# Layer norms of three graph stages done block by block inside each stage's last pass

### What does this kernel compute?

```python
x = _layernorm(x + graph_conv_twice(x))      # agg = segment_sum(x[src], dst); agg @ w_rel + x @ w_root + b
x = _layernorm(x + _L1_gnn_ref(x))           # 5 rounds: h = 0.2 * segment_sum(w * h[row], col) + 0.8 * x
x = _layernorm(x + _L2_gnn_ref(x))           # 10 rounds: f = 0.9 * segment_sum(f[src] * weight, dst) + 0.1 * x
x = _layernorm(x + _L3_gnn_ref(x))           # gated messages, per edge, gathered and added up

def _layernorm(x, axis=-1, eps=1e-05):
    m = jnp.mean(x, axis=axis, keepdims=True)
    v = jnp.var(x, axis=axis, keepdims=True)
    return (x - m) / jnp.sqrt(v + eps)
```

### Which lines change?

The layer norm takes a range of tiles, and each stage's last pass calls it for the 7 tiles of each block, with what followed the norm, and signals that block. ScalarE takes its square root per block. The square root of the degrees is taken before conv2's pass. The norms of the fourth stage stay whole. In conv2 the split of the features into three bf16 parts is also done per block.

```diff
             def one_pass(p, parity, kind, last, beside):          # ScalarE
...
                         act.copy(ST[0:D1, h * HALF:(h + 1) * HALF], part[h][0:D1, 0:HALF]).then_inc(s_evA, 1)
+                    if last:
+                        sqrt(var[:, ds(j * BT, BT)], j + (norm_turn(kind) + 1))
...
-            def layernorm(to):
+            def layernorm(to, tiles, turn):                       # VectorE
+                n = BT if tiles is not ALL else TILES
+                bt = lambda t: t[:, tiles].unsqueeze(2).to_broadcast([P, n, D])
+                T, B_, small_, scl_, mean_, var_, fin_ = (t[:, tiles] for t in (TMP, B, small, scl, mean, var, fin))
+                st.done(v.tensor_reduce(mean_, T, AX, ALU.add))
+                st.done(v.tensor_scalar(mean_, mean_, 1.0 / D, None, ALU.mult))
+                st.done(v.tensor_tensor(T, T, bt(mean), ALU.subtract))
+                st.done(v.tensor_reduce(small_, T, AX, ALU.max, apply_absolute_value=True))
+                st.done(v.tensor_scalar(small_, small_, SMALL, None, ALU.is_le))
+                st.done(v.tensor_scalar(scl_, small_, SHRINK, None, ALU.add))
+                st.done(v.tensor_tensor(B_, T, bt(scl), ALU.mult))
+                st.done(v.tensor_tensor(B_, B_, B_, ALU.mult))
+                st.done(v.tensor_reduce(var_, B_, AX, ALU.add))
+                st.done(v.scalar_tensor_tensor(fin_, var_, 2.0 ** 128 * SHRINK ** 2, small_, ALU.is_lt, ALU.max))
+                st.done(v.tensor_tensor(fin_, fin_, scl_, ALU.mult))
+                st.done(v.tensor_scalar(small_, small_, EPS, None, ALU.mult))
+                v.scalar_tensor_tensor(var_, var_, 1.0 / D, small_, ALU.mult, ALU.add).then_inc(s_var, 1)
+                v.wait_ge(s_sd, turn)
+                settle(v, 2)
+                st.done(v.reciprocal(var_, var_))
+                st.done(v.tensor_tensor(var_, var_, fin_, ALU.mult))
+                st.done(v.tensor_tensor(to, T, bt(var), ALU.mult))
...
                     elif kind == "conv2":
                         v.tensor_tensor(TMP[:, tiles, :], jv[:, :, 0:D], B[:, tiles, :], ALU.add).then_inc(s_joinrd, 1)
+                        v.wait_ge(s_joinrd, b + 2)
+                        layernorm(X[:, tiles, :], tiles, j + (norm_turn(kind) + 1))
+                        st.done(v.tensor_tensor(fn[:, tiles, 0:D], X[:, tiles, :], dinv[:, tiles].unsqueeze(2).to_broadcast([P, BT, D]), ALU.mult))
+                        st.done(v.tensor_scalar(B[:, tiles, :], fn[:, tiles, 0:D], A_L1, None, ALU.mult))
+                        if_fits(lambda: split(0, tiles), SPLIT_STEPS)
+                        v.sem_inc(s_f, 1)
...
                         if not last:
                             if_fits(lambda: split(1 - parity, tiles), SPLIT_STEPS)
-                            v.sem_inc(s_f, 1)
+                        else:
+                            st.done(v.tensor_tensor(TMP[:, tiles, :], fn[:, tiles, 0:D], sqd[:, tiles].unsqueeze(2).to_broadcast([P, BT, D]), ALU.mult))
+                            st.done(v.tensor_tensor(TMP[:, tiles, :], TMP[:, tiles, :], X[:, tiles, :], ALU.add))
+                            layernorm(X[:, tiles, :], tiles, j + (norm_turn(kind) + 1))
+                            settle(v, 2)
+                            v.tensor_copy(fn[:, tiles, 0:D], X[:, tiles, :])
+                            st.done(v.tensor_scalar(B[:, tiles, :], X[:, tiles, :], A_L2, None, ALU.mult))
+                        v.sem_inc(s_f, 1)
...
+                        else:                                     # l2
+                            st.done(v.tensor_tensor(TMP[:, tiles, :], fn[:, tiles, 0:D], X[:, tiles, :], ALU.add))
+                            layernorm(X[:, tiles, :], tiles, j + (norm_turn(kind) + 1))
+                            v.tensor_tensor(TMP[:, tiles, :], X[:, tiles, :], mvec[:, tiles].unsqueeze(2).to_broadcast([P, BT, D]), ALU.mult).then_inc(s_h, 1)
...
-                if kind == "conv2":
-                    layernorm(X[:, :, :])
...
-                    st.done(v.tensor_tensor(feats(fn), X[:, :, :], bc(dinv), ALU.mult))
-                    st.done(v.tensor_scalar(B[:, :, :], feats(fn), A_L1, None, ALU.mult))
-                    if_fits(lambda: split(0, slice(0, TILES)), SPLIT_STEPS)
-                elif kind == "l1":
...
-                    layernorm(X[:, :, :])
...
-                else:
...
-                    layernorm(X[:, :, :])
...
-                v.sem_inc(s_f, BLOCKS)
+                if last:
+                    v.wait_ge(s_joinrd, (p_ + 1) * BLOCKS + 1)
...
-            sp.wait_ge(s_h, 1)
+            sp.wait_ge(s_h, BLOCKS)
             sp.dma_start(hv_d[:, 0:D].rearrange("(t p) d -> p t d", p=P), TMP[:, :, :]).then_inc(s_hd, 16)
```

More of the change, by code:

```diff
@@ L518, in per_block, with norm_turn @@
             steps = {"conv1": 7 * 2, "conv2": 2 * 4, "l1": 4, "l2": 0}[kind]
+            if last:
+                steps += {"conv2": NORM_STEPS + 2 + SPLIT_STEPS, "l1": NORM_STEPS + 3, "l2": NORM_STEPS + 1}[kind]
             return (0 if kind != "l1" else 2 if last else 2 + SPLIT_STEPS) + (0 if beside is None else BG_GRP) + steps
+        NORM_STEPS = 15
+        def norm_turn(kind):
+            return {"conv2": 1, "l1": 1 + BLOCKS, "l2": 1 + 2 * BLOCKS}[kind]
+        LAST_NORMS = 1 + 3 * BLOCKS
         def in_bf16(kind):
@@ L945, in _, with sqrt @@
             root.n = 0
[L947 to L951, removed]
+            def sqrt(a, turn):
+                act.wait_ge(s_var, turn)
+                act.activation(a, a, ACT.Sqrt).then_inc(s_sd, 1)
             def one_pass(p, parity, kind, last, beside):
@@ L986, in _ @@
                     root()
-                if last:
-                    sqrt(var)
-                if kind == "conv2":
-                    sqrt(sqd)
+                    sqrt(sqd[:, :], 1)
             with act.Fori(0, UNITS // 2) as i:
@@ L1000, in _ @@
                     act.copy(LANE_T[u], pair[0][:, :]).then_inc(s_lane_t, 1)
-            sqrt(var)
-            sqrt(var)
+            sqrt(var[:, :], LAST_NORMS + 1)
+            sqrt(var[:, :], LAST_NORMS + 2)
         @block.tensor
@@ L1613, in place_some @@
+            ALL = slice(0, TILES)
             def place_some(p, kind, j):
@@ L1668, in one_pass @@
                             if_fits(lambda: split(1 - parity, tiles), SPLIT_STEPS)
-                            v.sem_inc(s_f, 1)
+                        else:
[6 more added lines that the diff above has]
+                        v.sem_inc(s_f, 1)
                     else:
                         v.scalar_tensor_tensor(fn[:, tiles, 0:D], jv[:, :, 0:D], 1.0 - A_L2, B[:, tiles, :], ALU.mult, ALU.add).then_inc(s_joinrd, 1)
+                        v.wait_ge(s_joinrd, b + 2)
                         if not last:
-                            v.wait_ge(s_joinrd, b + 2)
                             v.sem_inc(s_f, 1)
+                        else:
+                            st.done(v.tensor_tensor(TMP[:, tiles, :], fn[:, tiles, 0:D], X[:, tiles, :], ALU.add))
+                            layernorm(X[:, tiles, :], tiles, j + (norm_turn(kind) + 1))
+                            v.tensor_tensor(TMP[:, tiles, :], X[:, tiles, :], mvec[:, tiles].unsqueeze(2).to_broadcast([P, BT, D]), ALU.mult).then_inc(s_h, 1)
             def if_fits(body, steps):
@@ L1711, in _ @@
                     v.sem_inc(s_split, 1)
+                    st.done(v.tensor_scalar(sqd[:, :], deg[:, :], 1.0, None, ALU.add))
+                    st.done(v.reciprocal(dinv[:, :], sqd[:, :]))
+                    v.tensor_scalar(acoef[:, :], dinv[:, :], 1.0 - A_L1, None, ALU.mult).then_inc(s_var, 1)
+                    v.wait_ge(s_sd, 1)
+                    st.done(v.reciprocal(dinv[:, :], sqd[:, :]))
                 if p_ == FIRST_L2:
@@ L1724, in _ @@
                         one_pass(p_ + 1 + 2 * i, 1 - par, kind, False, None if beside is None else beside + 1 + 2 * i)
-                fn = Fb[1 - par]
                 if p_ == 0:
@@ L1729, in _ @@
                     sum_up()
[L1730 to L1733, removed]
-                    layernorm(X[:, :, :])
[L1736 to L1740, removed]
-                    st.done(v.tensor_tensor(feats(fn), X[:, :, :], bc(dinv), ALU.mult))
-                    st.done(v.tensor_scalar(B[:, :, :], feats(fn), A_L1, None, ALU.mult))
-                    if_fits(lambda: split(0, slice(0, TILES)), SPLIT_STEPS)
-                elif kind == "l1":
-                    st.done(v.tensor_tensor(TMP[:, :, :], feats(fn), bc(sqd), ALU.mult))
-                    st.done(v.tensor_tensor(TMP[:, :, :], TMP[:, :, :], X[:, :, :], ALU.add))
-                    layernorm(X[:, :, :])
-                    v.tensor_copy(feats(fn), X[:, :, :])
-                    st.done(v.tensor_scalar(B[:, :, :], X[:, :, :], A_L2, None, ALU.mult))
-                else:
-                    st.done(v.tensor_tensor(TMP[:, :, :], feats(fn), X[:, :, :], ALU.add))
-                    layernorm(X[:, :, :])
```

(9 more changed lines are left out.)

### Where does the old version spend its time?

How to read it: one execution, slowest core, us unless ns; L and a number is a source line. 1 busy time by engine, 2 the same in 40 slices (tenths; PEclk the granted TensorE clock), 3 DMA queues, 4 the chain that set the end, 5 groups by cost and what they waited for, 6 DMA issues and landing times.

```text
span 10429.5 us, 152581 instructions
## 1 busy us (share of the span) xinstructions
PE 8326.1 (80%) x49971; PEld 4286.7 (41%) x49971; DVE 4394.5 (42%) x10073; ACT 2422.1 (23%) x5988; POOL 4760.7 (46%) x3525
## 2 busy tenths in 40 slices
PE   3999999968899997999999999998888455555553
PEld 2444444435455552333333333333323344444443
DVE  5999999965543432000000000000000355555555
ACT  1567889930000001111101110000000111111111
POOL 5988888400000003555445554540000477777774
PEclk7999999978999998999999999999999655555555
DMA  1134345567899998999999999999999533333334
GB/s 32 56 130 186 149 161 214 235 189 261 305 365 366 362 355 301 389 390 390 385 389 389 390 385 388 389 395 410 410 410 410 138 63 62 63 62 63 62 63 41
DMA packets 1499979, 2660.43 MB, mean 255 GB/s; under 512 B 567637, under 2 KB 949749, under 8 KB 1478583
## 3 DMA queue, kind: packets, MB, share of 16 engines
q1 hardware_dynamic: 1380535, 2467.16, 64.6%
q0 software_dynamic: 111680, 114.40, 5.6%
q10 hardware_dynamic: 7536, 76.01, 1.8%
HBM read 2330.11 MB, written 359.04 MB: 258 GB/s over the span
## 4 chain that ended last, share of the span: by engine, by line
SPq 37%; DVE 21%; PE 16%; POOL 16%; issue 8%; DMA 1%; POOLq 0%; ACT 0%; DVEq 0%
SPq L635 28%; POOL slots L770 15%; PE ps L1162 14%; DVE B L1401 12%; SPq L624 8%; DVE F L1399 6%; POOL work L770 1%; PE ps L1172 1%; DMA slots<-W_d 0%; PE ps L1112 0%; DVE ST L1650 0%; DMA slots<-hv_d,JS 0%; DMA slots<-coef_d 0%; SPq L541 0%; PE ps L1107 0%
## 5 line engine op out<-in xcount | busy, mean ns | idle before, releaser
L1162 PE MATMUL ps<-slots,F 128*49 128x448 f32 x13720 | 3197.9, 561 | 321.7 <-DMA slots<-W_d 321.2
L821 POOL DMA_INDIRECT coef_d<-work,IS x1568 | 1518.5, 968 | 3527.9 <-DVE work L1641 3075.7
L770 POOL DMA_INDIRECT slots<-hv_d,JS x1664 | 1623.5, 976 | 1710.4 <-DVE JS L1763 1204.1
L1162 PEld LDWEIGHTS ps<-slots,F 128*49 128x49 f32 x13720 | 1004.9, 127 | 2241.6 <-issue 2216.1
L1073 PE MATMUL ps<-F,B 128*128 128x392 bf16 x7374 | 1655.1, 330 | 23.4 <-ACT B L908 21.6
L770 POOL DMA_INDIRECT slots<-rec_d,slots x160 | 1515.0, 9469 | 232.5 <-PE ps L1057 188.3
L1401 DVE SCALAR_TENSOR_TENSOR B<-side,slots 128x384 bf16<-128x384 bf16 x2458 | 1509.1, 614 | 0.0
L1162 PE MATMUL ps<-slots 128*49 128x448 bf16 x14406 | 1389.0, 354 | 62.7 <-DVEq L1755 41.5
L1248 PE MATMUL ps<-slots 128*128 128x49 f32 x3328 | 758.2, 415 | 776.8 <-DVE slots L1787 776.8
L1650 DVE COPY ST<-ps 49x448 f32<-49x448 f32 x238 | 149.3, 627 | 2423.9 <-PE ps L1162 2416.7
L1248 PEld LDWEIGHTS ps<-slots 128*128 128x128 f32 x3328 | 725.6, 330 | 820.3 <-issue 820.3
(11 more groups left out here) (279 smaller groups left out, 5961.3 us busy)
## 6 DMA issues: line engine op xcount, KB each, us to landing
slots<-W_d SPq DMA_DIRECT2D x980, 1568.0 KB, 18.9
slots<-Cb_d SPq DMA_DIRECT2D x686, 784.0 KB, 6.7
W_d<-slots SPq DMA_DIRECT2D x56, 2744.0 KB, 8.6
Cb_d<-slots SPq DMA_DIRECT2D x56, 1372.0 KB, 12.3
coef_d<-TMP ACTq DMA_DIRECT2D x8, 5355.0 KB, 16.3
slots<-coef_d SPq DMA_DIRECT2D x208, 204.0 KB
work<-ea_d SPq DMA_DIRECT2D x196, 160.0 KB, 15.0
ea_d<-in_edge_attr ACTq DMA_DIRECT2D x25, 1250.0 KB, 6.6
```

The source lines that it names most:

```text
L770: return g.indirect_dma_start(out=to, out_offset=None, in_=table, in_offset=bass.IndirectOffsetOnAxis(ap=index, axis=0))
L821: g.indirect_dma_start(out=coef_d[:, :], out_offset=bass.IndirectOffsetOnAxis(ap=IS[q][:, c:c + 1], axis=0), in_=CO[:, q, c, :], in_offset ...
L1162: ins = nc.tensor.matmul(part[h][o:o + D1, 0:HALF].rearrange("p (u n) -> p u n", u=UPH), FP[parity][:, m % 3, t, 0:D1] if bf16 else Fb[par ...
```

### How fast was the old version?

| | |
|---|---|
| median of three runs | 10429.68 us |
| the profiled execution: its own time | 10431.26 us |
| its span in the trace | 10429.5 us |
| TensorE busy | 8326.1 us (80%) |
| VectorE busy | 4394.5 us (42%) |
| ScalarE busy | 2422.1 us (23%) |
| GpSimd busy | 4760.7 us (46%) |
| DMA, mean over the span | 255 GB/s |
| mean granted TensorE clock | 0.857 |

### What happened to the run time?

The edit saved 0.61% of the run time.

| | before | after |
|---|---|---|
| median | 10430.78 us (4 runs, 10427.88 to 10432.15) | 10366.56 us (4 runs, 10362.56 to 10370.32) |
| ratio, 95% interval | | 0.9939 (0.9922 to 0.9956) |
| span of the profiled execution | 10429.5 us | 10366.1 us |
| TensorE busy | 8326.1 us | 8329.1 us |
| VectorE busy | 4394.5 us | 4451.2 us |

A forecast was written before the change was run, and what follows sets the result against it. At three stage ends TensorE, or what follows it, was taken to wait for a serial VectorE chain over 49 tiles. 36 - 8 + (30.5 - 10) + (26.4 - 9) = 66 us saved; predicted 10363 us, range 10345 to 10381.

The forecast's parts named there:

- The end of conv2: After conv2's last join TensorE idles 41.5 us behind VectorE's chain; all but 6 us of the wait goes, saving 36.
- The pass of conv2: Inside conv2, 11 to 13 us of VectorE work per block meet 10.7 us idle; six blocks slip 1.3 us each, 8 back.
- Between l1 and l2: Between the five-round and ten-round stages, the 30.5 us chain holding back the next stage's first loads shrinks to 10 us.
- After l2: After the ten-round stage, the 26.4 us chain delaying the node-table store shrinks to 9 us.
- The strongest way to be slower: Small operations cost 24 us per block: conv2 slips 78 us, stage ends save only 44, kernel about 10464 us; slower 0.02.
- The stage ends less the slip: Whole kernel: savings at three stage ends minus conv2's 8 us slip, 66 us saved in sum.

### Why was the prediction right?

The main cause of the measured gain: three serial VectorE chains over all 49 tiles, behind the last join of three stages (a join is TensorE's small product that adds up a block's partial sums), now run beside matmuls for six blocks out of seven. From the last join to what follows it (the next stage's first matmul after conv2 and after l1, the store of the node table after l2) they cost 43.3, 55.6 and 29.0 us before and 7.7, 33.7 and 11.7 us after, 74.9 us less; 9.0 us are given back inside conv2, and the kernel went from 10430.8 to 10366.6 us. With one of the three norms put back whole behind its pass, the trace shows the old gap back at that stage end alone: 41.7 us after conv2 (1.6 less than it was, since the root of the degrees stays ahead of the pass), 55.9 after l1, 29.3 after l2, with no later stage absorbing it. These kernels lay 40.8, 43.5 and 49.0 us below the kernel before, where the gaps would give 36.8, 41.5 and 46.1; their intervals are 11 to 21 us to either side, so these times agree with the gaps but do not prove them.

Point by point:

- The end of conv2 was forecast to save 36 us, because the next pass needs the last block's features only at its seventh chunk and because about 6 us were left for the turn between passes. It saved 35.6, and TensorE was idle for 5.9 us with "issue" as the releaser while the last norm was still running. Those 6 us were taken from a neighbouring pass boundary, where signals were already per block and the profile named a VectorE signal as what ended a 5.8 us wait. By the code the signal that TensorE needs there was given six blocks earlier, so the name is doubtful; that it is the same wait is inferred from its length. With all seven signals held back to the end of the last piece, the gap was 14.2 us, so this wait runs beside another and does not add to it.
- The pass of conv2 was forecast to slip by 8 us, 1.3 in each of six blocks, because 11 to 13 us were put into each where VectorE had 10.7 us idle. It slipped by 9.0: 12.1 us went into each of six blocks, VectorE's waits for the pass's matmuls fell from 64.3 to 0.7 us in them, and each block became 1.3 to 1.7 us longer. So this step held, in its mechanism and nearly in its size. With the ranking steps moved out of conv2 into l1 passes, and the norm pieces left where they are, the pass went back to 215.2 us.
- Between l1 and l2 20.5 us were forecast, 30.5 less an estimated 10 for the last piece; the piece took 9.0 and the gap shrank by 21.9. The view behind it held: the chain's end releases the loads, for with this norm whole again the new stage's first load of its matrix was issued at 3941 us instead of 3919.
- After l2 17.4 us were forecast and 17.3 came. The estimated 9 us of the last piece is what it took, in part by luck: 1.3 us of it is a load of ScalarE's table ahead of the root, which the estimate did not name, and the norm without such a load was shorter than the 7 to 8 us estimated, 6.5 us in the last conv2 block (2801.24 to 2807.76 us). The Trainium skill, ScalarE: Activation LUTs, section "What ACT_TABLE_LOAD costs", gives 1283 ns for such a load, and the trace agrees with 1.28 us.
- The strongest way to be slower, 24 us per block for the many small operations, was far off: norm, features and split take 10.8 us in the last conv2 block (2801.24 to 2812.05 us), where 11 were estimated.
- The stage ends less the slip give 65.9 us where 66 were forecast. The other stretches, to which the prediction gave nothing, came out 2.5 us longer together; 3.0 us longer is l2, which in later runs took 4163 to 4167 us instead of 4176 to 4179, so a few microseconds there say nothing of the change.

### What carries over to other kernels?

A per-stage epilogue that one engine does on everything can be cut along the blocks that the stage already has; what stays exposed is one block's piece, or less where the next consumer needs that block last: at conv2's end TensorE went on 5.8 us before the last piece was finished. Before that, add up what the engine then has per block against the block's length on the bound engine, counting its other side work: here 9 us of norm fitted beside one ranking step of 8 us (l1), and 10.8 us did not fit beside two (conv2) in a block of 30.8 us, once the evictions, the wait for the join and the loop's turn are counted, and moving the side work to blocks with room gave the 9 us back. When two engines share a loss, ask which one has no idle time left: the sum of the other's waits and slow stretches tells where the time went, not what would bring it back. A wait whose releaser the profile infers should be compared with a place where that releaser came early.

### What did the runs show of the hardware?

- A wait of 2 us can be followed by a lower clock, but need not be. In conv2 of the changed kernel a block of 294 matmuls took 28.18 us at a granted clock of 1.00 (2.4 GHz) after a wait of 0.9 us, and 29.7 to 29.9 us after waits of 2.2 to 2.5 us; the granted clock of the 15 us behind such a wait was 0.88 to 0.89, a mean between full speed and the lower level of 1.2 GHz. With the signals of conv2 held back to its end, one wait of 2.12 us was followed by 28.18 us at a clock of 1.00, and one of 2.07 us by 29.8 us at 0.89. It cost the pass little, as VectorE set its pace: with one slow block less it was 0.8 us shorter.
- At two turns from one pass's code to the next TensorE was idle with no signal or transfer that it still needed: from conv2 to l1 for 5.9 to 6.0 us, in every trace with the per-block signal there, and from l1's loop to its last pass for 5.7 to 5.8 us, in every trace. Inside the loop of passes no such gap stands, nor at the turns between the last passes of l2, where the first matmul starts 1.7 us after the last join's start, as it does inside a pass. By the code, the two turns with the gap are where TensorE jumps over a second version of the pass (f32, in the Else branch), which l2 does not have. The Trainium skill, Runtime: NRT & Kernel Launch, section "Instruction fetch mechanics", says that a taken branch to a target outside the small window of loaded instructions has to fetch it first. The gaps fit that, and so does their vanishing behind a longer wait; no run here changed the code's place to prove it.
- In the last pass of l2 ScalarE loads its table twice per block, once for the root and once back for its copies, 1.28 us each; in the last pass of l1 the root and the copies alternate with no load between them. In the very last block the load costs time: VectorE is idle 1.75 us for the root there, and 0.48 where no load stands ahead of it. The others cost nothing that shows: the last pass of l2 took 384.3 us with them and 384.5 in the kernel before. A root and a copy from the changed kernel's last l1 pass, and then two loads from near the end of its l2, in the timeline of ScalarE:

```profile
3871.84 0.21 ACT L960 ACTIVATE var<-var  x1 [10.76 <-DVE var L1613]
3877.43 0.53 ACT L982 COPY ST<-ps 49x448 f32<-49x448 f32 x1 [5.39 <-PE ps L1170]
...
8058.06 1.28 ACT L960 ACT_TABLE_LOAD   x1 [8.76 <-DVE var L1613]
8059.35 0.21 ACT L960 ACTIVATE var<-var  x1
8076.31 1.28 ACT L982 ACT_TABLE_LOAD   x1 [16.74 <-PE ps L1170]
8077.60 0.53 ACT L982 COPY ST<-ps 49x448 f32<-49x448 f32 x1
```
